# A fused four-layer kernel: normalising, softplus remainder and time-step copy of the mixer on other engines

## The edit

The normalising of the tokens goes to ScalarE as x*rstd + (-mean*rstd), in two halves; the addition of epsilon, the root and the two products for the shift go to GpSimd. The copy of the time-step columns goes to ScalarE. The remainder is split: w-1 on ScalarE, the subtraction of e on GpSimd. The time-step projections and what follows from them come one step later, and the two last parts of softplus on VectorE two steps apart.

```diff
-                 19: "DT0", 20: "DT1", 21: "DT2", 22: "DT3", 23: "XT0", 24: "XT1"}
+                 20: "DT0", 21: "DT1", 22: "DT2", 23: "DT3", 24: "XT0", 25: "XT1"}
...   GpSimd
                 if i == 18:
-                    pool.wait_ge(d_ln, q * 3 + 3)
-                    pool.tensor_tensor(rstd[0:T, :], veps[0:T, :], half[0:T, :], ALU.pow).then_inc(g_rstd, 1)
+                    pool.wait_ge(d_ln, q * 2 + 2)
...
+                    pool.tensor_tensor(shift[0:T, :], mv[0:T, :, 0], half[0:T, 2 * QUAD:3 * QUAD], ALU.mult).then_inc(g_rstd, 1)
+                    pool.tensor_tensor(rstd[0:T, :], mv[0:T, :, 1], half[0:T, QUAD:2 * QUAD], ALU.add).then_inc(g_rstd, 1)
...
+                    pool.tensor_tensor(rstd[0:T, :], rstd[0:T, :], half[0:T, 0:QUAD], ALU.pow).then_inc(g_rstd, 1)
...
+                    pool.tensor_tensor(shift[0:T, :], shift[0:T, :], rstd[0:T, :], ALU.mult).then_inc(g_rstd, 1)
...
-                if i in (27, 28):
+                if i in (28, 30):
...
                     pool.tensor_tensor(du[b][:, r], delta[b][:, r], u[b][:, r], ALU.mult).then_inc(g_du, 1)
+                if i in (26, 28):
...
+                    pool.wait_ge(a_sp, q * 8 + 4 * r + 4)
+                    pool.tensor_tensor(absz[:, part], upad[:, part, :, TAPS - 1:], absz[:, part], ALU.subtract).then_inc(g_sp, 1)
...   ScalarE
+                if i in (19, 20):
+                    if i == 19:
+                        act.wait_ge(g_rstd, q * 4 + 4)
+                    for s in (2 * (i - 19), 2 * (i - 19) + 1):
+                        ins = act.activation(xn[0:T, s, :], fresh[0:T, s, :], ACT.Identity,
+                                             scale=rstd[0:T, s:s + 1], bias=shift[0:T, s:s + 1])
...
+                if i == 19:
+                    made(w, "XP")
+                    act.activation(dts, pp[0:RANK, 0:C], ACT.Copy).then_inc(a_dts, 1)
-                if 20 <= i <= 23:
+                if 21 <= i <= 24:
...
-                for r in {22: (0,), 23: (0,), 24: (0, 1), 25: (1,)}.get(i, ()):
+                for r in {23: (0,), 24: (0,), 25: (0, 1), 26: (1,)}.get(i, ()):
...
                         act.activation(lnw[:, part], wpart, ACT.Ln).then_inc(a_sp, 1)
+                        act.wait_ge(a_sp, at + 3)
+                        act.activation(wpart, wpart, ACT.Identity, bias=half[:, 2 * QUAD:2 * QUAD + 1]).then_inc(a_sp, 1)
...   VectorE
-                    layer_norm_stats(dve, fresh, stats, mv, veps, d_ln, q * 3, spare[:])
+                    ...the same without the addition of EPS
-                if i == 20:
-                    dve.wait_ge(g_rstd, q + 1)
-                    for s in range(QUAD):
-                        ins = dve.tensor_scalar(xn[0:T, s, :], fresh[0:T, s, :], mv[0:T, s, 0:1], rstd[0:T, s:s + 1],
-                                                ALU.subtract, ALU.mult)
...
                     dve.wait_ge(pp_made, use(w, "XP") + 1)
-                    dve.tensor_copy(dts, pp[0:RANK, 0:C])
...
-                if i in (26, 27):
+                if i in (27, 29):
...
-                    dve.scalar_tensor_tensor(out=absz[:, part], in0=wpart, scalar=-1.0, in1=absz[:, part],
-                                             op0=ALU.add, op1=ALU.subtract).then_inc(d_sp, 1)
+                    dve.wait_ge(g_sp, q * 2 + r + 1)
                     dve.tensor_tensor(lnw[:, part], lnw[:, part], absz[:, part], ALU.subtract).then_inc(d_sp, 1)
...   TensorE, the first time-step projection
+                    if j == 0:
+                        pe.wait_ge(a_dts, q + 1)
```

More of the change, by code:

```diff
@@ L96, in mixer_phase @@
         sel = m.sb("sel", [96, 2 * NS, P], BF16)
-        half = m.sb("half", [P, QUAD])
+        half = m.sb("half", [P, 3 * QUAD])
         patches = m.sb("patches", [P, KTOK, QUAD * ROWS])
@@ L110, in mixer_phase @@
         spare = m.sb("spare", [1, 1])
-        veps = m.sb("veps", [P, QUAD])
         rstd = m.sb("rstd", [P, QUAD])
+        shift = m.sb("shift", [P, QUAD])
         xn = m.sb("xn", [P, QUAD, D])
@@ L144, in mixer_phase @@
         g_rstd = m.sem("g_rstd")
-        d_xn = m.sem("d_xn")
+        a_xn = m.sem("a_xn")
+        a_dts = m.sem("a_dts")
+        g_sp = m.sem("g_sp")
         a_tap = m.sem("a_tap")
@@ L239, in load @@
                     sp.wait_ge(kept, 32 * q)
-                    sp.wait_ge(d_xn, q)
+                    sp.wait_ge(a_xn, q)
                 sp.dma_start(fresh[IMG:T, :, :], quad_of(io["txt"], q)).then_inc(text_in, 16)
@@ L283, in _ @@
         def _(pool):
-            pool.memset(half[:], -0.5).then_inc(consts, 1)
+            pool.memset(half[:, 0:QUAD], -0.5).then_inc(consts, 1)
+            pool.memset(half[:, QUAD:2 * QUAD], EPS).then_inc(consts, 1)
+            pool.memset(half[:, 2 * QUAD:3 * QUAD], -1.0).then_inc(consts, 1)
             pool.memset(sel[:], 0.0).then_inc(consts, 1)
             pool.memset(upad[:, :, :, 0:TAPS - 1], 0.0).then_inc(consts, 1)
-            pool.wait_ge(consts, 3)
+            pool.wait_ge(consts, 5)
             for a in range(3):
@@ L296, in pre_a @@
                 if i == 18:
-                    pool.wait_ge(d_ln, q * 3 + 3)
-                    pool.tensor_tensor(rstd[0:T, :], veps[0:T, :], half[0:T, :], ALU.pow).then_inc(g_rstd, 1)
+                    pool.wait_ge(d_ln, q * 2 + 2)
+                    if not first(q):
+                        pool.wait_ge(a_xn, q)
+                    pool.tensor_tensor(shift[0:T, :], mv[0:T, :, 0], half[0:T, 2 * QUAD:3 * QUAD], ALU.mult).then_inc(g_rstd, 1)
+                    pool.tensor_tensor(rstd[0:T, :], mv[0:T, :, 1], half[0:T, QUAD:2 * QUAD], ALU.add).then_inc(g_rstd, 1)
+                    pool.wait_ge(g_rstd, q * 4 + 2)
+                    pool.tensor_tensor(rstd[0:T, :], rstd[0:T, :], half[0:T, 0:QUAD], ALU.pow).then_inc(g_rstd, 1)
+                    pool.wait_ge(g_rstd, q * 4 + 3)
+                    pool.tensor_tensor(shift[0:T, :], shift[0:T, :], rstd[0:T, :], ALU.mult).then_inc(g_rstd, 1)
             def pre_b(i, w, q, b):
@@ L307, in pre_b @@
                         pool.tensor_tensor(u[b][:, j, :, :], u[b][:, j, :, :], tap_out(k, j, b), ALU.add).then_inc(g_conv, 1)
-                if i in (27, 28):
-                    r = slice(2 * (i - 27), 2 * (i - 27) + 2)
-                    pool.wait_ge(d_sp, q * 6 + 3 * (i - 27) + 3)
-                    if i == 27:
+                if i in (28, 30):
+                    r = slice(i - 28, i - 26)
+                    pool.wait_ge(d_sp, q * 4 + (i - 28) + 2)
+                    if i == 28:
                         pool.wait_ge(a_u, q + 1)
                     pool.tensor_tensor(du[b][:, r], delta[b][:, r], u[b][:, r], ALU.mult).then_inc(g_du, 1)
+                if i in (26, 28):
+                    r = (i - 26) // 2
+                    part = slice(2 * r, 2 * r + 2)
+                    pool.wait_ge(a_sp, q * 8 + 4 * r + 4)
+                    pool.tensor_tensor(absz[:, part], upad[:, part, :, TAPS - 1:], absz[:, part], ALU.subtract).then_inc(g_sp, 1)
             def products(i, q, b):
@@ L361, in _ @@
             act.wait_ge(aconsts, 2)
-            act.wait_ge(consts, 6)
+            act.wait_ge(consts, 8)
             act.wait_ge(dconsts, 2)
@@ L369, in pre_a @@
             def pre_a(i, w, q):
-                if i in (24, 25):
-                    k = i - 24
+                if i in (19, 20):
[4 more added lines that the diff above has]
+                                             scale=rstd[0:T, s:s + 1], bias=shift[0:T, s:s + 1])
+                    if i == 20:
+                        ins.then_inc(a_xn, 1)
+                if i in (25, 26):
+                    k = i - 25
                     made(w, f"XT{k}")
@@ L379, in pre_b @@
                     if j == 0:
-                        act.wait_ge(d_sp, q * 6)
+                        act.wait_ge(d_sp, q * 4)
                     act.activation(upad[:, j, :, TAPS - 1:], pp[:, 0:C].rearrange("p (s t) -> p s t", s=QUAD),
@@ L400, in pre_b @@
                     act.preload_act_table_set("natural_log_exp_and_others")
-                if 20 <= i <= 23:
-                    j = i - 20
+                if i == 19:
+                    made(w, "XP")
+                    act.activation(dts, pp[0:RANK, 0:C], ACT.Copy).then_inc(a_dts, 1)
+                if 21 <= i <= 24:
+                    j = i - 21
                     made(w, f"DT{j}")
@@ L408, in pre_b @@
                         .then_inc(pp_read, 1)
-                for r in {22: (0,), 23: (0,), 24: (0, 1), 25: (1,)}.get(i, ()):
+                for r in {23: (0,), 24: (0,), 25: (0, 1), 26: (1,)}.get(i, ()):
                     part = slice(2 * r, 2 * r + 2)
                     wpart = upad[:, part, :, TAPS - 1:]
-                    at = q * 6 + 3 * r
-                    if (r, i) in ((0, 22), (1, 24)):
+                    at = q * 8 + 4 * r
+                    if (r, i) in ((0, 23), (1, 25)):
                         act.wait_ge(pp_read, use(w, f"DT{2 * r + 1}") + 1)
```

(39 more changed lines are left out.)

## What the kernel has to compute

```python
def _layernorm(x, axis=-1, eps=1e-05):
    m = jnp.mean(x, axis=axis, keepdims=True)
    v = jnp.var(x, axis=axis, keepdims=True)
    return (x - m) / jnp.sqrt(v + eps)
...
    gate = jax.nn.sigmoid(x @ W2 + b2)
    u = x @ W1 + b1
    u = jax.nn.sigmoid(_causal_depthwise_conv(u, conv_w, conv_b))
    y = _selective_scan(u, ...)        # h = exp(delta*A)*h + delta*B*u ;  y = sum_n h*C + u*D
    return y * gate @ Wo + bo
...
    delta = jax.nn.softplus(xp[..., :DT_RANK] @ dt_proj_w + dt_proj_b)
...
h = h + _L0_attn_ref(_layernorm(h, axis=-1), ...)
```

## Where the time went without the edit

| | before |
|---|---|
| time, median of 3 runs (lowest to highest) | 4713.95 us (4707.06 to 4719.04) |
| the profiled execution's own time | 4702.47 us |
| its span | 4700.7 us |
| busy PE, DVE, ACT, POOL over the span | 80%, 66%, 40%, 50% |
| granted TensorE clock, mean | 0.877 |
| one scan (L520), one product with C (L529), on VectorE | 2.04 us, 1.10 us |
| one input product 128x904 (L324), one root 113x4 (L298), on GpSimd | 2.10 us, 1.02 us |

### One profiled run, no edit

The page is one execution under the profiler, slowest core; times in us unless marked ns, Lnnn a source line. Parts: engine busy times, 40 slices in busy tenths (PEclk is TensorE's granted clock), DMA queues, the critical chain, the costliest instruction groups (busy, mean ns, idle before and its releaser), DMA issues. The chain is left out here.

```text
span 4700.7 us, 58501 instructions
## 1 busy us (share of the span) xinstructions
PE 3740.4 (80%) x17806; PEld 2264.3 (48%) x17806; DVE 3095.3 (66%) x4004; ACT 1902.2 (40%) x3660; POOL 2340.8 (50%) x1696
## 2 busy tenths in 40 slices
PE   5778787777788787775888784899999996399990
PEld 2334333333334343332766663566666665366560
DVE  3999898989988899887566665566666655300112
ACT  4556565555555555552133331233333333221210
POOL 4676676666767766674222222344444331640325
PEclk7899898888898898889588886999999997599995
DMA  2000000000000000001211113000000002442656
GB/s 66 14 22 22 22 19 11 21 14 21 21 22 21 19 11 22 12 0 45 66 29 30 29 31 96 13 23 26 26 26 23 26 28 61 141 153 93 183 145 143
DMA packets 167140, 211.05 MB, mean 45 GB/s; under 512 B 15472, under 2 KB 151344, under 8 KB 166640
## 3 DMA queue, kind: packets, MB, share of 16 engines
q1 hardware_dynamic: 153424, 171.00, 12.0%
q0 software_dynamic: 12288, 33.57, 2.9%
q10 hardware_dynamic: 1184, 3.58, 0.2%
HBM read 137.52 MB, written 70.58 MB: 44 GB/s over the span
## 5 line engine op out<-in xcount | busy, mean ns | idle before, releaser
L324 POOL TENSOR_TENSOR m_dbu<-m_du,m_bs 128x904 f32<-128x904 f32 x512 | 1071.7, 2102 | 471.0 <-DVE m_hs L520 470.6
L520 DVE TENSOR_TENSOR_SCAN m_hs<-m_da,m_dbu 128x904 f32<-128x904 f32 x512 | 1042.2, 2036 | 58.5 <-ACT m_da L455 35.2
L639 PE MATMUL m_py<-m_hs,idf 128*128 128x452 f32 x2048 | 1001.1, 617 | 1.2 <-DVE m_hs L529 1.2
L455 ACT ACTIVATE m_da<-m_delta,m_nega 128x448 f32<-128x448 f32 x1024 | 605.8, 628 | 317.0 <-DVE m_hs L520 306.5
L529 DVE TENSOR_TENSOR m_hs<-m_hs,m_pc 128x904 f32<-128x904 f32 x512 | 560.8, 1095 | 55.1 <-PE m_pc L630 39.9
L639 PEld LDWEIGHTS m_py<-m_hs,idf 128*128 128x128 f32 x2048 | 441.2, 216 | 270.4 <-issue 251.8
L630 PE MATMUL m_pc<-m_bc,m_sel 96*128 96x452 bf16 x512 | 202.2, 395 | 373.9 <-DVE m_hs L529 373.9
L1412 POOL TENSOR_TENSOR ga_pr<-ga_pr,ga_rec 113x1808 f32<-113x1808 f32 x64 | 205.4, 3209 | 559.3 <-DVE ga_rec L1487 559.3
L2065 DVE COPY ex_ans<-ex_pd 128x512 f32<-128x512 f32 x32 | 22.1, 692 | 463.3 <-PE ex_pd L2118 463.3
L1483 DVE TENSOR_REDUCE ga_tot<-ga_pr 113x16 f32<-113x1808 f32 x64 | 130.3, 2036 | 295.1 <-ACT ga_pr L1428 295.1
L630 PEld LDWEIGHTS m_pc<-m_bc,m_sel 96*128 96x128 bf16 x512 | 50.3, 98 | 560.2 <-DVE m_hs L529 544.9
(11 more groups left out here) (259 smaller groups left out, 6679.1 us busy)
## 6 DMA issues: line engine op xcount, KB each, us to landing
e_wi<-in_ewi SPq DMA_DIRECT2D x16, 1024.0 KB, 5.1
e_wo<-in_ewo SPq DMA_DIRECT2D x16, 1024.0 KB, 7.8
m_patches<-in_patches SPq DMA_DIRECT2D x16, 768.0 KB, 5.7
places<-ga_zero SPq DMA_DIRECT2D x64, 128.0 KB, 1.7
ex_tok<-places SPq DMA_DIRECT2D x16, 512.0 KB, 8.8
answers<-ex_ans SPq DMA_DIRECT2D x16, 512.0 KB, 9.5
h<-m_fresh SPq DMA_DIRECT2D x16, 448.0 KB
m_h<-h SPq DMA_DIRECT2D x16, 448.0 KB
```

The costliest lines, as they stand in the source:

```text
L324: pool.tensor_tensor(dbu[i % 4][:], du[b][:, 2 * jp:2 * jp + 2].rearrange("p j s t -> p j (s t)"), bs[:, n, :].unsqueeze(1).to_broadcast([ ...
L455: ins = act.activation(da[i % 2][:, j * C:(j + 1) * C].rearrange("p (s t) -> p s t", s=QUAD)[:, :, 1:T], delta[b][:, 2 * jp + j, :, 1:T], ...
L520: dve.tensor_tensor_scan(cell[:].rearrange("p j c -> p (j c)"), da[i % 2][:, 0:2 * C], dbu[i % 4][:].rearrange("p j c -> p (j c)"), 0.0, A ...
L639: ins = pe.matmul(py[:, j, 0:C], idf[:, :], hs[i % 4][:, j, :], start=(n == 0), stop=(n == NS - 1))
```

## Expected

The prediction took VectorE to set the mixer's pace: 14 quads at 7.5 us (105 us), about 4 us for a fifteenth, less some microseconds for longer chains before the first scan, from 4714 to 4609 us, range 4580 to 4655 us.

## On the chip

| | before | changed |
|---|---|---|
| time, median (lowest to highest), same chip | 4710.51 us (4706.88 to 4719.04) | 4633.54 us (4625.33 to 4641.42) |
| the profiled execution's own time; its span | 4702.47 us; 4700.7 us | 4641.42 us; 4639.7 us |
| start of the mixer's last scan | 2195.2 us | 2128.9 us |

A forecast was written before the change was run, and what follows sets the result against it.

The forecast's parts named there:

- VectorE's removed work counted in full: Mixer, per quad: two remainders, four normalising passes, epsilon addition and time-step copy leave VectorE, together 8.5 us.
- an earlier projection: Step 19: a layer-norm gap shorter by 1.35 us may keep TensorE's clock up before its projection; 0.5 us counted.
- VectorE sets the pace: Mixer, nine steady quads: VectorE busy 1082 of 1200 us, so what leaves it should leave the time.
- the layer norm's part leaves the time: Per quad, four normalising passes (2.25 us in sequence) and the epsilon addition (1.35 us) leave VectorE and the time.
- The 3.29 us wait: VectorE's wait at step 19 for TensorE's projection, which ran behind a slow sum after a long layer-norm gap.
- The receiving engines have idle time: Added work per quad, about 4.3 us on ScalarE and 7 us on GpSimd, leaves both under 100 us.
- Two remainders of 2.13 us: Softplus, per quad: two remainder passes of 2.13 us each leave VectorE, counted in full as saved time.
- The crowding at steps 24 to 27: ScalarE has some 6 us of work in step 26 against 3.1 us; VectorE's step 27 pair covers most; 1.5 us off.

## Review

### Why the prediction had the direction and missed a quarter of the gain

The forecast was 4609 us (4580 to 4655), a gain of 105 us: 7.5 us in each of 14 quads, from VectorE's removed work counted in full, less 1.5 us for crowding on ScalarE and plus 0.5 us for an earlier projection. The kernel took 4633.5 us, a gain of 77 us. By the starts of VectorE's scans (a step lasts from one to the next) a steady quad fell by 4.22 us. Over the mixer's sixteen quads that is 68 us; as the first scan starts 2.6 us later, the last one starts 66 us earlier in the profiled executions, of which the changed kernel's was the slowest of its four runs.

- **VectorE sets the pace, and the layer norm's part leaves the time: right.** The epsilon addition (1.35 us) and the scalings (2.25 us) left steps 17 and 20 shorter by 1.10 and 2.17 us. The copy (0.62 us) and the earlier projection shortened step 19 by 1.19 us; with the normalising moved and the copy not, that step fell by 0.56 us, which is about the 0.5 us counted for the projection. (The 3.29 us wait that the prediction read there is of one quad; over ten quads it averaged 2.65 us.)
- **The receiving engines have idle time: right, but it did not decide.** The pieces that came to GpSimd took 4.5 us a quad (two subtractions of 1.95 us, three small operations of 0.20 us) where about 7 us were counted. What cost time was the place of the new pieces in the queues, not their sum.
- **"Two remainders of 2.13 us" as a gain of 4.27 us: this step failed, and it is the main cause of the shortfall.** Steps 26 to 29, the place of the remainders, grew by 1.05 us. With the remainder put back on VectorE, and all else as changed, the kernel was no slower but took 0.9809 of the time before, against 0.9838. So the split freed no time, and it probably cost some: a quad's steps 26 to 29 were 0.8 us shorter with the two passes back.
- **The price itself was half a wait.** Ahead of the first scan, where GpSimd is idle, the remainder took 1.10 us. In the steady stretch it took 2.13 us because a GpSimd product ran beside it. This wait belongs to the place, not to the pass: with only the places changed and the remainder still on VectorE, the first of the two passes met no product and took 1.09 us. And in the changed kernel, without any remainder there, the last addition of softplus takes 2.88 us beside a product where it had taken 1.10. Moving this pair one step later brought it back to 1.10 us and the time to 4610.75 us.
- **The crowding at steps 24 to 27: seen, but under-counted.** VectorE's pair at step 27 was to cover it. It cannot: the wait stands ahead of the pair. TensorE's queue holds the C row behind a row that waits for ScalarE's transposed copy, which stands behind the logarithm and w-1, 2.4 us a quad; 1.1 us more is a wait for the decay at step 26. Against the 1.5 us allowed that is 3.5 us; some 1.0 us of it came with the new places, as it was there with the remainder still on VectorE. Moving the logarithm and w-1 one step later removed the 2.4 us, and the kernel took 4593.07 us; with this and the pair both a step later it took 4567.99 us.
- **What the sum had no term for: the new places.** The later projections and the spread softplus pieces alone, with no work taken off VectorE, gained 35.0 us. They ended VectorE's waits at steps 30 and 31 for rows of C, which TensorE issues behind sums of 3.22 us (1.88 us of waits a quad before, none after). The normalising alone gained only 17.6 us, since steps 22 and 23 gave back 2.2 us of the 3.8 us that it saved in a quad. The change without the split of the remainder gained 92.3 us, 40 us more than these two together. About half of that is a smaller loss at steps 21 to 25 once the projections come later (0.8 us a quad and not 2.2; over 15 quads an estimate of 21 us); the time-step copy has its share in the rest and was not run alone.

So 77 us came about as 92 us, for the moved layer norm and copy together with the new places, less some 15 us by the ratios for the split of the remainder. That the time fell inside the range was in part luck: the sum held neither a remainder that gives nothing (it counted some 60 us for it) nor places that give 35 us, and these two errors point opposite ways. The growth of steps 0 to 4 (1.1 us a quad, waits for TensorE) was not tried. From kernel to kernel these steps vary by as much, between 19.8 and 21.4 us, with no instruction moved there, so differences of that size between two kernels are not to be put down to the part that was edited.

### What to carry to other kernels

Price an instruction that is to leave an engine by its duration where its neighbours are idle, and ask who inherits the wait that was booked in it. The answer decides: in the changed kernel the pair behind the second remainder inherited its wait, while the waits of the epsilon addition and the scalings left with them (their steps gained 3.27 us of 3.60 booked; ahead of the first scan the two take 1.55 us). Behind those two stands a scan, which keeps its 2.04 us beside a GpSimd product. Then walk the in-order queue of each receiving engine step by step: a pass added ahead of a copy that frees a shared buffer is paid by whoever stands behind that buffer, on any engine. Moving work and moving its place are two changes; run each alone.

### What the runs showed of the hardware

A VectorE pass and a GpSimd product, both reading two tensors of SBUF (the tiles that the kernel makes with `m.sb`), ran one after the other, and the wait is booked as busy time. The timeline of the kernel before shows it ahead of the first scan, and at step 26 of a later quad:

```profile
82.42 1.10 DVE L506 SCALAR_TENSOR_TENSOR m_absz<-m_upad,m_absz 128x904 f32<-128x904 f32 x1 [11.11 <-ACT m_lnw L423]
...
85.70 1.09 DVE L506 SCALAR_TENSOR_TENSOR m_absz<-m_upad,m_absz 128x904 f32<-128x904 f32 x1
85.87 2.88 POOL L313 TENSOR_TENSOR m_du<-m_delta,m_u 128x904 f32<-128x904 f32 x1 [19.17 <-DVE m_delta L511]
86.83 2.87 DVE L509 TENSOR_TENSOR m_lnw<-m_lnw,m_absz 128x904 f32<-128x904 f32 x1
...
1137.11 2.10 POOL L324 TENSOR_TENSOR m_dbu<-m_du,m_bs 128x904 f32<-128x904 f32 x1 [1.12 <-DVE m_hs L520]
...
1138.08 2.09 DVE L506 SCALAR_TENSOR_TENSOR m_absz<-m_upad,m_absz 128x904 f32<-128x904 f32 x1
```

GpSimd's product, issued 0.17 us into VectorE's pass, takes 2.88 us and not 2.09. VectorE's next subtraction, issued while that product runs, takes 2.87 us and not 1.10. At 1138.08 the remainder ends 0.96 us after the product. The product with C, which has one input in PSUM (made with `m.ps`), keeps its 1.10 us beside the same GpSimd products. The Trainium skill, page "SBUF — State Buffer", section "Who interferes with whom", says that a VectorE instruction with two SBUF inputs and a GpSimd instruction that reads SBUF block each other, and that the second to issue waits until the first is done; these rows agree. The epsilon addition and the scalings read one tensor of SBUF and were held too. Here is the epsilon addition ahead of the first scan, and in the steady stretch, where it ends with the product:

```profile
65.43 0.17 DVE L70 TENSOR_SCALAR m_veps<-m_mv 113x4 f32<-113x4 f32 x1
...
1099.41 2.10 POOL L324 TENSOR_TENSOR m_dbu<-m_du,m_bs 128x904 f32<-128x904 f32 x1
...
1100.19 1.35 DVE L70 TENSOR_SCALAR m_veps<-m_mv 113x4 f32<-113x4 f32 x1
```

Of the 8.5 us that the change took from VectorE in a quad, 4.1 us were waits, by the difference to the same pieces ahead of the first scan: 1.03 us in each remainder, 1.18 us in the epsilon addition (1.35 less 0.17 us) and 0.87 us in the scalings (2.25 less 1.38 us).
